# Feed-forward with quantised activations: the largest magnitudes as a running maximum of chunks

**Profile.** How to read it: one execution, slowest core, us unless ns; L and a number is a source line. 1 busy time by engine, 2 the same in 40 slices (tenths; PEclk the granted TensorE clock), 3 DMA queues, 4 the chain that set the end, 5 groups by cost and what they waited for, 6 DMA issues and landing times. The chain is left out here.

```text
span 2370.9 us, 57565 instructions
## 1 busy us (share of the span) xinstructions
PE 2135.0 (90%) x19526; PEld 1592.6 (67%) x19527; DVE 1485.9 (63%) x4177; ACT 1102.3 (46%) x2381; POOL 984.6 (42%) x1105
## 2 busy tenths in 40 slices
PE   6999999999999998998999999959978889777873
PEld 5888888888789986565666666636667878533332
DVE  5777777777656654883333333337767776787772
ACT  4666666666644532284222222223335555434542
POOL 4444444444300003353666666631114343136455
PEclk9999999999989978999999999979999999889996
DMA  4111111001000003041222222345520000000002
GB/s 136 32 31 30 30 34 36 30 30 40 10 11 9 9 10 109 0 195 30 82 86 88 86 86 87 86 166 195 198 91 9 9 7 9 3 1 1 0 0 71
DMA packets 120510, 128.80 MB, mean 54 GB/s; under 512 B 77537, under 2 KB 95074, under 8 KB 119138
## 3 DMA queue, kind: packets, MB, share of 16 engines
q1 hardware_dynamic: 104994, 87.12, 12.0%
q0 software_dynamic: 13824, 37.77, 5.1%
q10 hardware_dynamic: 1600, 2.72, 0.3%
HBM read 96.11 MB, written 27.26 MB: 52 GB/s over the span
## 5 line engine op out<-in xcount | busy, mean ns | idle before, releaser
L542 ACT ACTIVATE xa_prob<-xa_neg_s,xa_neg_max 128x256 f32<-128x256 f32 x512 | 224.5, 499 | 141.6 <-DVE xa_neg_max L420 141.6
L1907 PE MATMUL ex_ps_h<-moew_w,ex_xT 128*128 x576 | 273.1, 597 | 1.6 <-DVE ex_xT L1955 1.6
L1955 DVE COPY ex_xT<-ex_ps_x 128x256 f32<-128x256 f32 x144 | 61.2, 425 | 247.0 <-PE ex_ps_x L1914 247.0
L420 DVE CUSTOM_DVE_ANT_0 xa_neg_s<-xa_ps_s,xa_mask 128x256 f32<-128x256 f32 x512 | 191.4, 421 | 33.8 <-PE xa_ps_s L607 19.6
L1884 POOL DMA_INDIRECT ex_xg<-xn_rows,moe_in_row x144 | 139.6, 970 | 105.4 <-PE ex_ps_x L1914 96.5
L636 PEld LDWEIGHTS xa_ps_o<-xa_v,xa_probT 128*64 128x64 f32 x4096 | 141.3, 138 | 48.2 <-issue 43.0
L549 ACT ACTIVATE xa_probT<-xa_ps_s 128x512 f32<-128x512 f32 x256 | 152.0, 594 | 43.4 <-PE xa_ps_s L618 42.3
L636 PE MATMUL xa_ps_o<-xa_v,xa_probT 128*64 128x34 f32 x4096 | 170.2, 228 | 0.1
L1889 POOL DMA_INDIRECT expert_outs<-ex_y,moe_out_row x144 | 142.1, 987 | 60.9 <-ACT ex_y L1944 59.1
L618 PE MATMUL xa_ps_s<-g_ident,xa_prob 128*128 128x128 f32 x1024 | 163.9, 283 | 2.7 <-ACT xa_prob L542 2.4
L1940 ACT ACTIVATE ex_act_g<-ex_ps_h 128x256 f32<-128x256 f32 x144 | 55.2, 383 | 234.6 <-PE ex_ps_h L1907 234.6
(11 more groups left out here) (315 smaller groups left out, 5023.7 us busy)
## 6 DMA issues: line engine op xcount, KB each, us to landing
xa_ctxT<-in_ctxT_dram SPq DMA_DIRECT2D x32, 512.0 KB, 3.7
xb_ctx_rows<-in_ctx_rows_dram SPq DMA_DIRECT2D x32, 512.0 KB, 3.7
xb_expert_y<-expert_outs SPq DMA_DIRECT2D x32, 512.0 KB, 4.4
moew_w<-in_moe_w_dram SPq DMA_DIRECT2D x8, 1024.0 KB, 11.8
xn_rows<-rs_xn SPq DMA_DIRECT2D x8, 512.0 KB, 2.9
moew_xw<-in_moe_w_dram SPq DMA_DIRECT2D x8, 512.0 KB, 20.6
out_dram<-g_x SPq DMA_DIRECT2D x1, 4096.0 KB, 13.5
g_x<-in_x_dram SPq DMA_DIRECT2D x2, 1536.0 KB, 16.2
```

The source lines that it names most:

```text
L420: ins = nc.vector.tensor_tensor_reduce(neg_s[:, u % 2, g, :], ps_s[j][:, g * S:(g + 1) * S], mask[:, b, :], -1.0, 3e38, ALU.add, ALU.min, ...
L542: ins = nc.scalar.activation(prob[:, u % 2, i, :], neg_s[:, u % 2, i, :], ACT.Exp, bias=neg_max[:, u % 2, i:i + 1], scale=-1.0)
L1907: mm = nc.tensor.matmul(ps_h[1 - par][:, :], xT[:, 1 - par, k, :], c.w1[:, own, k, :], start=(k == 0), stop=(k == KC - 1))
```

**Old kernel.**

- time, median of 3 runs: 2374.3 us (2369.7 to 2375.06)
- the profiled execution's own time: 2372.7 us
- its span: 2370.9 us
- busy over the span: PE 2135.0, DVE 1485.9, ACT 1102.3, POOL 984.6 us
- busy in 2200 to 2250 us of the span, inside the feed-forward: PE 39.53, DVE 34.44, ACT 28.63, POOL 27.28 us
- granted TensorE clock there, as a share of full speed: 0.93

**Computes.**

```python
def act_quant(x):
    scale = 127.0 / jnp.clip(jnp.max(jnp.abs(x), axis=-1, keepdims=True), 1e-05)
    return jnp.clip(jnp.round(x * scale), -128, 127) / scale
...
    h = bit_linear(x, w1)                                            # 256 -> 1024
    h = depthwise_conv1d(h.transpose(0, 2, 1), conv_w, conv_b)       # 3 taps along the tokens
    h = h.transpose(0, 2, 1)
    h = jax.nn.silu(h)
    return bit_linear(h, w2)                                         # 1024 -> 256
```

**Change tried.** Both long reductions go, and the maximum of the two halves. Instead ScalarE writes the absolute value of each chunk of `y` into one of two buffers `size`, and VectorE folds each into `peak` as it comes, as a copy for the first chunk and as a maximum for the other seven, four chunks behind the first product. `peak` is now double-buffered by tile and no longer by half. The transposes of `peak`, the VectorE scales from them, ScalarE's `diag2` and the TensorE product that broadcasts it each come one chunk later, and `diag2` now follows `xr` and `diag1` on ScalarE.

```diff
--- before.py
+++ after.py
@@ -2267,7 +2267,7 @@
         back_b = ph.sb("back_b", [P, 2, W])
         scale_b = ph.sb("scale_b", [P, 2, W])
         y = ph.sb("y", [P, 2, FC, W])
-        peak = ph.sb("peak", [P, 2, W])
+        peak, size = ph.sb("peak", [P, 2, W]), ph.sb("size", [P, 2, W])
         hq = ph.sb("hq", [P, 2, FC, W], BF16)
         ps_h = [ph.ps(f"h{i}") for i in range(2)]
         ps_y = [ph.ps(f"y{i}") for i in range(2)]
@@ -2279,6 +2279,7 @@
         back_done, back_ready = ph.sem("back_done"), ph.sem("back_ready")
         h_done, h_ready = ph.sem("h_done"), ph.sem("h_ready")
         taps_done, y_ready = ph.sem("taps_done"), ph.sem("y_ready")
+        size_ready = ph.sem("size_ready")
         silu_ready, peak_ready, peak_done = ph.sem("silu_ready"), ph.sem("peak_ready"), ph.sem("peak_done")
         top2_ready, scale2_ready = ph.sem("top2_ready"), ph.sem("scale2_ready")
         diag2_ready, scale_done, scale_ready = ph.sem("diag2_ready"), ph.sem("scale_done"), ph.sem("scale_ready")
@@ -2348,17 +2349,6 @@
                                                h[:, j % 4, :, 1:T + 1], cw[:, j, 1:2],
                                                ps_y[j % 2][:, :].rearrange("p (b t) -> p b t", t=T),
                                                ALU.mult, ALU.add).then_inc(y_ready, 1)
-                    g, half = (s - 1, 0) if f == 7 else (q, 1)
-                    if f in (3, 7) and live(g, n):
-
-                        dve.wait_ge(silu_ready, FC * g + 4 * half + 4)
-                        wait(dve, peak_done, g)
-                        V.tensor_reduce(peak[:, half, :],
-                                        y[:, (par + 1 + half) % 2, 4 * half:4 * half + 4, :].rearrange("p j t -> p t j"),
-                                        AX.X, ALU.max, apply_absolute_value=True).then_inc(peak_ready, 1)
-                        if half:
-                            dve.wait_ge(peak_ready, 3 * g + 2)
-                            V.tensor_tensor(peak[:, 0, :], peak[:, 0, :], peak[:, 1, :], ALU.max).then_inc(peak_ready, 1)
                     if f == 0 and live(s, n) and later(s):
                         feed.statistics(dve, nc, s)
                     if f == 1 and live(s, n) and later(s):
@@ -2369,7 +2359,7 @@
                     if f == 4 and live(s, n) and later(s):
                         wait(dve, diag1_ready, s)
                         feed.scale(dve, nc, s)
-                    if f == 4 and live(q, n):
+                    if f == 5 and live(q, n):
                         dve.wait_ge(peak_done, q + 1)
                         wait(dve, diag2_ready, q)
                         V.tensor_reduce(top2[:, :], ps_x[:, :].rearrange("p (i c) -> p i c", i=G), AX.X, ALU.max)\
@@ -2382,6 +2372,17 @@
                         V.tensor_scalar(scale2[:, :], scale2[:, :], 127.0, None, ALU.mult)
                         V.tensor_scalar(back2[:, par, :], top2[:, :], w_mean[:, 1:2], 1.0 / 127, ALU.mult, ALU.mult)\
                             .then_inc(scale2_ready, 1)
+                    g, j = unit(s, f, 4)
+                    if live(g, n):
+                        yp = (par + 1 + (f < 4)) % 2
+                        dve.wait_ge(size_ready, FC * g + j + 1)
+                        if j == 0:
+                            wait(dve, peak_done, g - 1)
+                            ins = V.tensor_copy(peak[:, yp, :], size[:, j % 2, :])
+                        else:
+                            dve.wait_ge(peak_ready, FC * g + j)
+                            ins = V.tensor_tensor(peak[:, yp, :], size[:, j % 2, :], peak[:, yp, :], ALU.max)
+                        ins.then_inc(peak_ready, 1)
                     if f in (1, 2) and live(last, n):
                         for i in (2 * f - 2, 2 * f - 1):
                             dve.wait_ge(o_done, G * last + i + 1)
@@ -2408,6 +2409,12 @@
                         act.wait_ge(back_done, s + 1)
                         wait(act, h_ready, FC * (s - 1))
                         nc.scalar.activation(back_b[:, par, :], ps_b[:, :], ACT.Copy).then_inc(back_ready, 1)
+                    g, j = unit(s, f, 4)
+                    if live(g, n):
+                        act.wait_ge(silu_ready, FC * g + j + 1)
+                        wait(act, peak_ready, FC * g + j - 1)
+                        nc.scalar.activation(size[:, j % 2, :], y[:, (par + 1 + (f < 4)) % 2, j, :], ACT.Abs)\
+                            .then_inc(size_ready, 1)
                     g, j = unit(s, f, 3)
                     if live(g, n):
                         yj = y[:, (par + 1 + (f < 3)) % 2, j, :]
@@ -2420,12 +2427,6 @@
 
                         nc.scalar.activation(hq[:, gp, j, :], y[:, gp, j, :], ACT.Identity,
                                              bias=rounding[:, 1:2]).then_inc(hq_ready, 1)
-                    if f == 4 and live(q, n):
-                        act.wait_ge(scale2_ready, q + 1)
-                        wait(act, scale_done, q)
-                        for i in range(G):
-                            ins = nc.scalar.activation(diag2[:, i, :], c.ident[:, :], ACT.Copy, scale=scale2[:, i:i + 1])
-                        ins.then_inc(diag2_ready, 1)
                     if f == 5 and live(s, n):
                         act.wait_ge(scale1_ready, s + 1)
                         wait(act, xT_done, KC * s)
@@ -2437,6 +2438,12 @@
                         for i in range(G):
                             ins = nc.scalar.activation(diag1[:, i, :], c.ident[:, :], ACT.Copy, scale=back1[:, i:i + 1])
                         ins.then_inc(diag1_ready, 1)
+                    if f == 5 and live(q, n):
+                        act.wait_ge(scale2_ready, q + 1)
+                        wait(act, scale_done, q)
+                        for i in range(G):
+                            ins = nc.scalar.activation(diag2[:, i, :], c.ident[:, :], ACT.Copy, scale=scale2[:, i:i + 1])
+                        ins.then_inc(diag2_ready, 1)
             tile_steps(act, step, n=n, lag=4)
 
         @block.tensor
@@ -2466,15 +2473,15 @@
                             mm = nc.tensor.matmul(ps_y[j % 2][:, :], tap[:, i, j, :],
                                                   h[:, j % 4, :, 2 * i:2 * i + T], start=(i == 0), stop=(i == 1))
                         mm.then_inc(taps_done, 1)
-                    if f == 3 and live(q, n):
-                        pe.wait_ge(peak_ready, 3 * q + 3)
+                    if f == 4 and live(q, n):
+                        pe.wait_ge(peak_ready, FC * q + FC)
 
                         pe.wait_ge(xqT_ready, KC * (q + 2) if not isinstance(q, int) else KC * min(n, q + 2))
                         for i in range(G):
-                            mm = nc.tensor.transpose(ps_x[:, i * P:(i + 1) * P], peak[:, 0, i * P:(i + 1) * P],
+                            mm = nc.tensor.transpose(ps_x[:, i * P:(i + 1) * P], peak[:, par, i * P:(i + 1) * P],
                                                      c.ident[:, :])
                         mm.then_inc(peak_done, 1)
-                    if f == 5 and live(q, n):
+                    if f == 6 and live(q, n):
                         pe.wait_ge(diag2_ready, q + 1)
                         pe.wait_ge(back_ready, q + 2 if not isinstance(q, int) else min(n, q + 2))
                         nc.tensor.matmul(ps_b[:, :], ones[:, :], diag2[:, :, :].rearrange("p i t -> p (i t)"),
```

**Forecast.** TensorE and VectorE were taken to bound a 35.5 us feed-forward step in turn. A net 3.5 us over seven steps (24.5 us) plus 3 us in the drain made 27.5 us saved: 2347 us, range 2332 to 2366.

**Outcome.** Faster: a run takes 1.0% less time than it did.

The kernel after takes 2348.8 us in the median (2347.6 to 2350.1, 4 runs) against 2373.7 us: a ratio of 0.9898, 95% interval 0.9881 to 0.9915, so 20 to 28 us less. Run a second time beside other kernels it was 2352.3 us against 2371.7 us, 19.4 us less by medians, ratio 0.9910 (0.9882 to 0.9938).

The account below looks back on a forecast made before the run.

Parts of the forecast that it names:

- The running maximum frees VectorE of 0.5 to 3 us a step: VectorE in a steady feed-forward step: 8.5 us of reductions and maximum become 5.5 to 8 us, in pieces fitting between chunks.
- About 5 of the 6.3 us at the peak should go: TensorE at f = 3: of 4.52 us waiting for the peak plus slow taps, about 5 us a step should go.
- the clock's share: TensorE's taps after the peak wait: 3.62 us at the lower clock for taps that cost 1.88 us soon after.
- The later scales give back 1.5 us a step: Scales, `diag2` and its broadcast now stand right before the transposes of `xr`; TensorE waits there, about 1.5 us a step.
- ScalarE's 5.8 us a step are off the path: ScalarE gains eight passes of 0.72 us a step, off the path, since it was busy 28.6 of 50 us.
- The sum: Whole feed-forward: net 3.5 us a step times seven, 24.5 us, plus 3 us in the drain, 27.5 us.
- the forecast mechanism: TensorE at f = 3: without the reduction holding VectorE, most of the 4.52 us wait and the slow taps go.
- the forecast way: In the drain: 3.7 + 1.1 us of serial peak become about 1.5 us, saving another 3 us.
- The way to a slower kernel: Every VectorE maximum takes 1.39 us beside GpSimd, no wait saved: a step 3.4 us longer, 2398 us; chance of slower 0.06.

**Why the prediction was right, and where its steps were wrong.**

**The outcome and its main cause.** The kernel got 24.9 us faster by medians (ratio 0.9898, 20 to 28 us); 2347 us had been forecast, in 2332 to 2366. The traces place 19.5 us in the feed-forward, and the remaining 3.5 us of the two profiles ahead of it, where a second profile of the same kernel hardly had them; measured a second time, the gain was 19.4 us by medians. The main cause is that TensorE no longer asks for the tile's peak, the largest magnitudes of its tokens, in the chunk in which VectorE makes it. With only this part of the change, the reductions kept, the kernel took 2359.6 us (ratio 0.9949), 12 us less; TensorE's wait for the peak fell from 4.52 to 2.36 us, and a full step (one tile's turn with the pipeline filled) from 35.4 to 33.7 us in the mean, where the whole change has 33.6 us. This part moves four groups of instructions, which were not tried one by one; that the later transposes matter, and not the new order on ScalarE, is read from that wait. With only the running maximum the kernel took 2372.2 us (0.9989): nothing that can be told from none. In the traces of the feed-forward the later peak alone saves 11.3 us, the running maximum alone loses 0.5, and both together save 19.5. What both have over the later peak alone lies in the steps 2 and 3, which fill the pipeline (25.6 and 30.7 us against 31.0 and 32.8), and 1.0 us at the end. The running maximum alone is faster in step 2 and at the end, by 3.8 and 5.0 us, and loses it in full steps that are 2.1 us longer.

**"The running maximum frees VectorE of 0.5 to 3 us a step": right for its own instructions, wrong for the engine.** Two reductions and a maximum, 8.5 us a tile, became a copy and seven maxima, 6.9. But VectorE was busy 26.27 us in a step before and 26.38 after. The normalisation of the next tile, 1.37 us for four instructions, became 3.77 us, and GpSimd's own work in a step went from 19.15 to 20.94 us. In the old order the reduction of 3.7 us stood in front of it and it started 0.5 us after GpSimd had finished; without the reduction it starts in the middle of GpSimd's work. The forecast priced the contention of the new maxima with GpSimd (0.93 us in the mean, inside the 0.69 to 1.39 us assumed) and never that of an old instruction that would move in time.

With GpSimd's second pass left out, the four were back at 0.41 us each and a step took 31.1 us. With the normalisation on ScalarE and GpSimd's work whole, a step took 31.0 us and the kernel 2341.6 us, 2334.8 us with ScalarE's absolute values also moved ahead. With the same normalisation on ScalarE and the reductions kept, a step took 32.5 us. So the running maximum is worth 1.5 us in a full step when the normalisation is out of the way, and nothing while it is on VectorE.

The Trainium skill, page "SBUF — State Buffer", section "Who interferes with whom", says that GpSimd shares VectorE's second port pair: `tensor_scalar` can take it in a two-port mode, `tensor_tensor` with both inputs in SBUF contends with GpSimd's reads, and `tensor_reduce` never contends on trn2. By that, the change swapped instructions that leave GpSimd alone for ones that don't. The trace agrees: the reductions took 3.63 to 3.81 us with GpSimd at work or not, GpSimd's second pass went from 1.04 to 1.21 us in the mean, and the four `tensor_scalar` from 1.37 to 3.77 us. Which port it was, no run here shows.

**"About 5 of the 6.3 us at the peak should go": mis-sized.** The 6.3 us were TensorE's wait of 4.52 us and taps at a lower clock behind it. In a full step the wait fell from 4.52 to 2.32 us, not to 1, since the last maximum stands behind the longer normalisation. The taps behind it took 2.99 us in one step (3.62 before) and ran at full clock in another, and that step was no shorter: 33.61 us at a granted clock of 1.00, 33.62 to 33.64 us at 0.95. So the clock's share, 1.7 us in the forecast, was worth nothing in a full step of the kernel after, and such a step saved 1.3 to 2.0 us where 3.5 had been forecast. Putting the last maximum in front of the normalisation changed nothing: 2350.7 us, steps of 33.7 to 34.2 us, with the wait moved to the taps. The normalisation one chunk later, against the first scales, was worse: 2358.1 us, and 5.2 us more in the trace of the feed-forward.

**"The later scales give back 1.5 us a step": wrong, nothing was given back.** Moved alone, peak and scales together saved 1.8 us a full step in the mean. TensorE makes the next chunk's products in place of idling (2.36 us of wait in place of 4.52). In the full steps its wait in front of the broadcast was 0.9 us after and 0.2 to 1.1 us before, and the one at the transposes of `xr` behind it fell from 1.4 to 0.8 us. The prediction had booked this part as a cost and the other as the gain.

**"ScalarE's 5.8 us a step are off the path": right.** ScalarE went from 16.98 to 21.48 us of a step, 4.5 us more, with 0.62 us for a pass where 0.72 had been assumed. VectorE did sit idle 4.9 us a step for one of the absolute values, but with them moved ahead the steps stayed at 33.2 to 33.8 us (2348.2 us, beside 2352.3 us, intervals overlapping). Even 2.3 us more on ScalarE, the normalisation, left the kernel faster.

**The sum: right by errors that cancel.** 3.5 us for each of seven steps was forecast, 24.5 us; the seven saved 16.4 us, 2.3 us each, from -0.3 to 6.1. The 6.1 are step 2, where GpSimd has no chunks yet beside them and the four normalising instructions take 1.38 us. There the forecast mechanism is seen: TensorE's wait of 3.99 us for the peak and the slow taps behind it (3.62 us) are both gone, and the granted clock of the step went from 0.89 to 1.00 of full speed. So what was forecast for the peak's wait fits a step without contention, and not the full ones. The end saved 3.1 us for 3 forecast, but not in the forecast way, which was that the last peak's own instructions take some 3 us less. The waits for the last two peaks fell by 6.6 us in all, but the way from the last peak to GpSimd's scale became 3.2 us longer, beside GpSimd and behind its work, and GpSimd's last tile started only 2.1 us earlier; 1.0 us more is TensorE's last product, 4.99 us in place of 5.96. The medians of the first comparison added some 5 us that the traces' feed-forward doesn't have; without this luck the gain is 19.5 us where 27.5 were forecast.

**The way to a slower kernel** (every maximum at 1.39 us, 2398 us) did not come about; the maxima took 0.93 us in the mean. But the running maximum alone did make a full step slower, 37.5 us for 35.4 in the mean, with the normalisation at 3.76 us in front of the peak.

**What to carry to other kernels.**

When a long instruction goes, look at what stood behind it in its queue and what that will now run beside: here four instructions that had been sheltered by a 3.7 us reduction came to lie beside GpSimd and took back the 1.5 us a step that the running maximum is worth without them. When a change has two parts, price and run each alone; asking for a result one chunk later cost nothing and gave nearly all that a full step gained. And where VectorE's work falls beside GpSimd's, a pass moved to ScalarE can be worth more than VectorE would need for it alone: the normalisation costs 2.3 us there against 1.37 us on VectorE with GpSimd idle, and still took the step from 33.6 to 31.0 us. In the kernel before, where a reduction sheltered it, the same move gained nothing (2371.9 us, ratio 1.0006).

**What the runs showed of the hardware that was not expected.**

- Four VectorE `tensor_scalar` of 256 float32, SBUF to SBUF, took 1.37 us beside an idle GpSimd and 3.77 us beside one that runs `tensor_tensor` of 512, 2.8 times as long; GpSimd's two additions beside them took 1.17 and 1.08 us, 1.04 us without. The maxima of 512 took 0.65 to 1.52 us in the kernel after, 0.93 us in the mean, and GpSimd's additions up to 1.50 us.
- A VectorE reduction of 2048 float32 into 512 results, four strided values to each, takes 3.71 us, 1.81 ns a value, while one of 1024 values into 4 results takes 1.21 us, 1.18 ns a value. Whether the stride or the number of results costs it was not tried.
- After the same wait of 2.32 us for the peak, TensorE's granted clock fell in three of the four full steps (0.95 over the step) and in one not at all (1.00), and the steps were equally long within 0.03 us.
